# Attention stage: where a layernorm's transposes and two pairs of projections stand beside the score products

**Profiler page.** One profiled execution on the slowest core, in us unless ns is written; L12 is line 12 of the kernel. 1 busy time (PEld: TensorE's weight loads), 2 busy tenths in 40 slices (PEclk: granted clock), 3 DMA queues, 4 the chain that ended last, 5 costly groups with the idle time before them and its releaser, 6 DMA issues. The chain is left out here.

```text
span 2300.6 us, 48033 instructions
## 1 busy us (share of the span) xinstructions
PE 1984.2 (86%) x16762; PEld 1396.6 (61%) x16762; DVE 1555.5 (68%) x3606; ACT 1289.4 (56%) x2315; POOL 879.7 (38%) x733
## 2 busy tenths in 40 slices
PE   6899999879996899999999998999999956766671
PEld 5678887745553566666666664666666634446561
DVE  5525446457774888888888885777777756645554
ACT  2444334345552576667667675777777745624551
POOL 0000000024433577777778774000000017745551
PEclk9999999989997899999999998999999967767875
DMA  8851000069800100000000000000000012136655
GB/s 294 322 191 36 22 20 11 1 265 420 358 3 24 51 1 1 0 0 0 0 0 0 0 0 21 2 0 0 0 0 0 1 49 90 44 90 174 183 145 164
DMA packets 78109, 171.54 MB, mean 75 GB/s; under 512 B 13677, under 2 KB 56990, under 8 KB 68614
## 3 DMA queue, kind: packets, MB, share of 16 engines
q1 hardware_dynamic: 65446, 154.26, 19.1%
q0 software_dynamic: 6624, 12.70, 1.6%
q10 hardware_dynamic: 5888, 2.62, 0.4%
HBM read 75.70 MB, written 94.81 MB: 74 GB/s over the span
## 5 line engine op out<-in xcount | busy, mean ns | idle before, releaser
L1285 POOL TENSOR_TENSOR c_both<-c_hid 128x512 f32<-128x512 f32 x384 | 492.2, 1290 | 142.4 <-ACT c_hid L1256 106.4
L1256 ACT ACTIVATE c_hid<-c_scaled,c_b 128x1024 f32<-128x1024 f32 x384 | 437.0, 1150 | 172.1 <-DVE c_scaled L1332 157.7
L1332 DVE TENSOR_TENSOR c_scaled<-c_p_h,c_shares 128x1024 f32<-128x1024 f32 x384 | 454.5, 1216 | 78.2 <-PE c_p_h L1199 77.2
L1204 PE MATMUL c_p_o<-c_both,c_w 128*128 128x512 f32 x768 | 390.7, 591 | 0.0
L1197 PE MATMUL c_p_h<-c_x_hi,c_w_hi 128*128 128x512 f32 x384 | 290.5, 757 | 2.6 <-DVE c_w_lo L1355 2.6
L643 POOL TENSOR_TENSOR d_ln_rstd<-d_ln_var,d_ln_power 128x2 f32<-128x2 f32 x48 | 34.1, 711 | 418.0 <-DVE d_ln_var L639 418.0
L1204 PEld LDWEIGHTS c_p_o<-c_both,c_w 128*128 128x128 f32 x768 | 144.4, 188 | 35.5 <-issue 2.2
L1199 PE MATMUL c_p_h<-c_x_hi,c_w_lo 128*128 128x512 f32 x384 | 151.7, 395 | 0.0
L1198 PE MATMUL c_p_h<-c_x_lo,c_w_hi 128*128 128x512 f32 x384 | 151.4, 394 | 0.0
L2373 POOL DMA_INDIRECT e_again<-e_by,e_bid x111 | 108.1, 974 | 106.1 <-DVE e_bid L2595 63.9
L248 POOL COPY a_work<-a_vec 128x64 f32<-128x64 f32 x4 | 1.2, 304 | 377.5 <-PE a_p_A L339 223.6
(11 more groups left out here) (323 smaller groups left out, 4632.5 us busy)
## 6 DMA issues: line engine op xcount, KB each, us to landing
slots<-b_blank SPq DMA_DIRECT2D x55, 1040.0 KB, 23.8
e_wb<-e_weights SPq DMA_DIRECT2D x111, 164.0 KB
band_scratch<-a_work SPq DMA_DIRECT2D x16, 1024.0 KB, 5.4
a_work<-band_scratch SPq DMA_DIRECT2D x16, 1023.5 KB, 8.0
a_raw<-in_Wc SPq DMA_DIRECT2D x16, 512.0 KB, 3.5
e_xb<-slots SPq DMA_DIRECT2D x111, 65.0 KB
e_yb<-e_again SPq DMA_DIRECT2D x12, 512.0 KB, 5.8
a_work<-in_x_tok SPq DMA_DIRECT2D x16, 256.0 KB, 2.9
```

The lines of the kernel that those rows point to most:

```text
L1204: nc.tensor.matmul(p_o[s][:, 0:N], w2[:, q, :], both[q % SLOTS][:, :], start=(q == 0), stop=(q == NQ - 1)).then_inc(s_down, 1)
L1256: nc.scalar.activation(hid[q % SLOTS][:, :, :], scaled[q % SLOTS][:, :, :], ACT.Gelu, bias=b1[:, q:q + 1]).then_inc(s_ge, 1)
L1285: nc.gpsimd.tensor_tensor(both[q % SLOTS][:, :], hid[q % SLOTS][:, 0, :], hid[q % SLOTS][:, 1, :], ALU.add).then_inc(s_bo, 1)
L1332: v.tensor_tensor(scaled[q % SLOTS][:, :, :], p_h[q % SLOTS][:, 0:N].unsqueeze(1).to_broadcast([128, 2, N]), shares[s][:, :, :], ALU.mult) ...
```

**Timings so far.**

- time, median of 3 runs (lowest to highest): 2301.93 us (2298.63 to 2302.06)
- profiled execution: its own time / its span: 2302.48 us / 2300.6 us
- PE, PEld, DVE, ACT, POOL busy, share of the span: 86%, 61%, 68%, 56%, 38%
- first and last start of the scores' first products (24 steps): 1428.6 us, 1844.8 us
- in 1428.60 to 1844.20 us (415.60 us): PE, PEld, DVE, ACT busy: 406.13, 283.20, 309.02, 314.91 us
- granted TensorE clock in that stretch: 1.00

**Task.**

```python
S, B, D = (256, 8, 128)          # sizes in the original; here 96 positions x 64 rows x 128
N_HEAD, D_HEAD = (8, 64)
q = (h @ Wq).reshape(s, b, n, dh)
k, v = jnp.split(h @ Wkv, 2, axis=-1)
...
k0 = (k - mu[0]).transpose(2, 1, 0, 3)
k1 = (k - mu[1]).transpose(2, 1, 0, 3)
d0 = -scale / 2.0 * _sqdist(qt, k0)
d1 = -1.5 * scale * _sqdist(qt, k1)
score = jnp.maximum(d0, d1)
...
prob = jax.nn.softmax(score, axis=1)
vec = jnp.einsum('ijbn,jbnd->ibnd', prob, v).reshape(s, b, n * dh)
x = h + vec @ Wo
mean = jnp.mean(x, axis=-1, keepdims=True)
var = jnp.mean(jnp.square(x - mean), axis=-1, keepdims=True)
return (x - mean) / jnp.sqrt(var + LN_EPS) * gamma + beta
```

**Change tried.** The transposes of the next layernorm stand behind the whole of tile 0's scores, and projection pair 2 behind the whole of tile 1's. Projection pair 3 goes behind the output product. On ScalarE, `relu` of tile 1 goes ahead of the copy of query piece 2. On VectorE, key piece 2 goes behind the distances of tile 1, and key piece 3 behind its shift and behind the residual of the step before. No instruction is added or taken away.

```diff
--- before.py
+++ after.py
@@ -1510,7 +1510,7 @@
                     nc.tensor.matmul(p_p[t][:, :], ln1.xT[:, t * 128:(t + 1) * 128], wv[:, :], start=True, stop=True)\
                         .then_inc(s_proj, 1)
 
-            def scores(g, s, t, between=None):
+            def scores(g, s, t):
                 pe.wait_ge(s_ksq, NT * g + t + 1)
                 pe.wait_ge(s_qsq, NHP * (g + 1))
                 if t > 0 or exists(g - 1):
@@ -1531,8 +1531,6 @@
                         p, rows = 2 * t + b, half(a)
                         last = nc.tensor.matmul(p_s[half(a ^ b), b, hp * 128:(hp + 1) * 128], q_sq[s][rows, hp, p * 64:(p + 1) * 64],
                                                 q_rows[rows, :], start=False, stop=hp == NHP - 1, skip_group_check=True)
-                    if hp == 1 and between is not None:
-                        between()
                 last.then_inc(s_s, 1)
 
             def turn(g, t):
@@ -1575,17 +1573,15 @@
             def body(g, s):
                 here, last, ahead = exists(g), exists(g - 1), exists(g + 1)
 
-                def next_x():
-                    ln1.to_columns(pe, g + 1)
-
-                if here:
-                    scores(g, s, 0, next_x if ahead else None)
-
                 def pair(hp):
                     if ahead:
                         project(g + 1, 2 * hp)
                         project(g + 1, 2 * hp + 1)
 
+                if here:
+                    scores(g, s, 0)
+                if ahead:
+                    ln1.to_columns(pe, g + 1)
                 if last:
                     turn(g - 1, 1)
                 pair(0)
@@ -1595,14 +1591,13 @@
                 if exists(g - 2):
                     ln2.to_columns(pe, g - 2)
                 if here:
-                    scores(g, s, 1, lambda: pair(2))
-                else:
-                    pair(2)
-                pair(3)
+                    scores(g, s, 1)
+                pair(2)
                 if exists(g + 2):
                     norm_rows(g + 2)
                 if last:
                     output(g - 1)
+                pair(3)
                 if here:
                     turn(g, 0)
                 if ahead:
@@ -1722,9 +1717,9 @@
                     copy_in(g + 2)
                 if exists(g - 2):
                     scale_y(g - 2)
-                query(2)
                 if here:
                     relu(g, 1)
+                query(2)
                 query(3)
                 if ahead:
                     key_squares(g + 1, 1 - s, 0)
@@ -1861,16 +1856,16 @@
                 key(1)
                 if here:
                     probabilities(g, 0)
-                key(2)
                 if exists(g - 2):
                     store_h(g - 2)
                 if here:
                     distances(g, 1)
-                key(3)
+                key(2)
                 if here:
                     shift(g, 1)
                 if last:
                     residual(g - 1, 1 - s)
+                key(3)
                 if exists(g + 2):
                     ln1.statistics(dve, g + 2)
                 if ahead:
```

**Outcome.** Change in run time: +0.48%.

The changed kernel takes 2312.56 us (2309.54 to 2317.14), the kernel before in the same comparison 2302.06 us (2297.74 to 2307.33): the ratio is 1.0048, with a 95% interval of 1.0036 to 1.006. The change makes the kernel slower by about 10.5 us. The profiled execution has a span of 2311.0 us, against 2300.6 us.

What follows compares the result with a forecast made beforehand. It took no single engine as the limit in the attention, but a ring of ScalarE and VectorE feeding TensorE. The ring, 0.7 us longer over 23 steps, adds 16 us to 2301.9 us: 2318 us forecast, range 2301 to 2334.

Steps and rivals of the forecast that it cites:

- The key piece 1.9 us later: On VectorE, key piece 3, placed behind shift and residual, ends about 1550.83 instead of 1548.96, 1.9 us later.
- The product 0.8 us later, and the next scores with it: On TensorE, the product needing the turned probabilities moves from 1551.89 to about 1552.7; the next scores start 0.8 us later.
- The next projection 0.7 us later, so the ring 0.7 us longer: The step's first projection waits for copied columns until near 1557.85 instead of about 1557.2, lengthening every step by 0.7 us.
- the ring: Attention's loop feeding TensorE: keys, squares, turned probabilities, values out, norm, columns, projections, keys again; claimed 0.7 us longer per step.
- The forecast's 23 steps: The full attention steps over which the forecast charged the longer ring, 16 us in all.
- The relu 0.8 us earlier: Tile 1's scores lose their break, so their relu on ScalarE comes some 0.8 us earlier.
- The rival that TensorE is the limit and only its hole is filled, 2286 us: The ring has slack and each step's 0.7 us TensorE hole is filled: about 2286 us; faster by over 0.2% given 0.14.

**Why the prediction was right in its direction and cause, and half again too high in its size.**

**Main cause.** The kernel is slower (2312.56 us against 2302.06 us, ratio 1.0048 with an interval of 1.0036 to 1.006) because VectorE makes the last piece of the next step's keys behind the shift of the second score tile and behind the residual. ScalarE, which works in its fixed order, holds back the squares of those keys, and with them the copy of the turned probabilities (the softmax's result, transposed by TensorE) that TensorE needs before it can go on to the next scores. Put back alone in the changed kernel, this one move gives the loss back: 1.0004 of the kernel before (0.9994 to 1.0014). Made alone in the kernel before, it costs 1.09% (0.91 to 1.26%).

**The chain and its slack.** From the end of that key piece to TensorE's product with the turned probabilities there are 1.77 us when ScalarE holds it up (key squares 1.15 us, copy of the turned probabilities 0.57 us, and short gaps), and from the product to the next scores 1.30 us. So the way from the second tile's scores to the next step's scores is the end of the key piece plus 3.07 us, once that is the longest way. Means over the steps in the loop:

| kernel | key piece ends, us after the second tile's scores start | + 3.07 | measured |
|---|---|---|---|
| before (another way is longer) | 6.27 | 9.34 | 10.46 |
| third projection pair behind the second tile's scores alone, in the kernel before (another way is longer) | 7.16 | 10.23 | 11.53 |
| key piece put back early in the changed kernel | 7.63 | 10.70 | 10.69 |
| after | 8.15 | 11.22 | 11.22 |
| both moves of the fourth projection pair alone, in the kernel before | 8.26 | 11.33 | 11.34 |
| key piece late alone, in the kernel before | 8.35 | 11.42 | 11.42 |

In the kernel before, another way is longer, that of TensorE's own work: the copy of the turned probabilities had ended 1.0 us before the product (1550.87 and 1551.89 us), and TensorE was busy with the values until then. So the key piece has 1.12 us to spare (10.46 - 9.34). The change makes it 1.88 us later; the slack takes 1.12 us, and 0.76 us is left; 0.76 us was measured.

**Two moves make the piece late.** VectorE's order is the larger one. With that undone in the changed kernel the piece still ends at 7.63 and not at 6.27 us, because its projection now stands behind TensorE's output product, and VectorE waits 1.28 us for it. The slack takes most of this, and 0.23 us a step of the 0.76 us remains (10.69 against 10.46 us). The gain of 0.16 us a step from the transposes hides most of that in the time. The forecast did not look at when the projection would be there; behind shift and residual the piece did not have to wait for it, so its sum lost nothing by that.

**The key piece 1.9 us later: right.** The forecast took it to end where the residual had ended. It measured 1.88 us.

**The product 0.8 us later, and the next scores with it: right.** The product measured 0.73 us, from 9.19 to 9.92 us after the second tile's scores, and the next scores 0.76 us. The forecast named ScalarE's order alone as the way. TensorE waits for the same key piece itself as well, 1.00 us before the second half of the values, since they go into the same bank. That half ended at 1557.83, 0.6 us before the product. An estimate from these rows, with ends of matmuls that the profile models: the hold on ScalarE is about 0.6 us of the product's delay, and TensorE's own wait the rest. No kernel was run in which the copy goes ahead of the squares.

**The next projection 0.7 us later, so the ring 0.7 us longer: mis-sized by 0.1 us.** The forecast put the transposes 2.9 us behind the start of the first tile's scores, which they now follow unbroken, and from there worked out that the projection gains only 0.1 us on the scores. The transposes measured 2.77 us, and the projection gains 0.16 us: it starts 3.83 instead of 3.98 us after those scores, and the way to the second tile's scores fell from 7.40 to 7.24 us. The move of the transposes alone also showed 7.24 us, and a time of 0.9979 of the kernel before. So the step grew by 0.60 us and not 0.70 us. The forecast's 23 steps were too many as well: the first two steps cost nothing, which leaves 21. 21 times 0.60 us is 12.6 us, the trace has 12.4 us, and the times of many executions say 10.5 us. The forecast was 16 us. The 2 us between trace and times lie within the scatter of single executions (2309.54 to 2317.14 us).

**The relu 0.8 us earlier: counted as a gain, and its price not seen.** The forecast listed the unbroken scores of the second tile, and with them the earlier relu (ScalarE's first operation on them), among the gains and took off nothing for them. The relu came 0.95 us earlier. But the break had given the third projection pair's copies time to leave the two shared banks. Without it and with the fourth pair right behind, TensorE's weight loads wait 0.62 us a step for the query copy and 1.13 us for the key copy, and this part alone costs 1.18% (0.95 to 1.41%). In the whole change that cost does not appear, because the fourth pair went behind the output product, which fills the time (its row is 1.89 us long). Two kernels that differ only in this place of the fourth pair show it: 1.0089 of the kernel before with the pair ahead of the output product, 1.0004 with it behind. In the changed kernel the projections' weight loads wait for a key copy only 5 times in all (4.1 us), where with the third pair's moves alone it was in every step. That the forecast came out near the measured time in spite of this was luck: the two parts cover each other, and it had not said so. The parts do not add up: -0.21% for the transposes, +1.18% for the third pair, +1.15% for the fourth would be 2.12%, and the whole is 0.48%. In the whole change the late key piece is what counts: it and the bank waits lengthen two ways that run side by side, and only the longer one counts; moving the fourth pair also ends the bank waits.

**The rival that TensorE is the limit and only its hole is filled, 2286 us: fell.** The hole was filled, and is worth 0.21% by itself, about 5 us (2295.79 us against 2300.6 us), not the 16 us that 0.7 us in each of 23 steps would give. The 0.7 us was too large to begin with: of the 14.9 us in 22 waits one was 3.3 us long, which leaves 0.55 us for each of the others, and a wait of 3.3 us is still there after the change. Most of the filled hole comes back as a later start of the transposes (2.77 instead of 2.20 us after the first tile's scores start), on which the next projections wait.

The Trainium skill, "PSUM — Partial Sum Buffer" (section "Engine vs sequencer instructions"), says that the queues of ScalarE and VectorE are strictly first in, first out, and that matmuls start and complete in program order. The traces agree: the copy of the turned probabilities starts only behind the held key squares (1557.74 behind 1556.68 us), though the transposes that it reads had been started at 1555.07 us. And in the kernel with the fourth pair ahead of the output product, that product stood behind the pair while its weight load waited 1.14 us for the bank.

**What to carry to other kernels.**

Before moving a piece of work in an engine's fixed order, ask who stands in line behind its consumer: here a 0.9 us piece on VectorE held back an unrelated copy on ScalarE, which held back TensorE. Compute each way through a step as (when the piece ends) plus (fixed tail), compare it with the present period to get the slack, and charge only what exceeds it. When a change has several parts, judge pairs of them too: a break that looks like a loss can be what hides a hand-over of a shared buffer, and here two parts that cost 1.2% each when made alone, with a third that gains 0.2%, cost 0.5% together.

**What the runs showed that was not expected.**

A longer idle time can go with a faster kernel. With the key piece put back early in the changed kernel, VectorE idles 1.28 us in each step for its projection, where the changed kernel has no such wait, and the time is 0.44% lower (1.0004 against 1.0048 of the kernel before, each by its own comparison). Likewise ScalarE's largest new wait, for the query projection (40.8 us in 25 times), costs nothing: it stays (1.84 us in a step) in the kernel that is as fast as the one before, because the work behind it has to wait for the key piece in any case.
